# The opening of a fused attention and expert kernel: loads in another order, queries of tile 0 before the value weights are split

**Profiler page.** How to read it: one execution, slowest core, us unless ns; L and a number is a source line. 1 busy time by engine, 2 the same in 40 slices (tenths; PEclk the granted TensorE clock), 3 DMA queues, 4 the chain that set the end, 5 groups by cost and what they waited for, 6 DMA issues and landing times.

```text
span 1768.1 us, 26485 instructions
## 1 busy us (share of the span) xinstructions
PE 1626.4 (92%) x8992; PEld 1105.3 (63%) x8992; DVE 903.0 (51%) x2080; ACT 830.5 (47%) x1017; POOL 572.2 (32%) x829
## 2 busy tenths in 40 slices
PE   5989999899898899988988899999999999999887
PEld 4753347633476334763336777778888888888775
DVE  5875339953399433894447657562212212212356
ACT  2567745577455775557764333332222222222354
POOL 0004420144300443005444343554344434434100
PEclk9989999999999999999999999999999999999998
DMA  9210000400003000032016354434897887785697
GB/s 361 68 48 1 0 1 1 87 10 0 2 1 84 13 0 0 1 84 54 10 30 170 140 187 150 161 140 154 244 232 203 221 243 202 201 266 131 167 250 173
DMA packets 89052, 198.57 MB, mean 112 GB/s; under 512 B 13055, under 2 KB 13183, under 8 KB 87024
## 3 DMA queue, kind: packets, MB, share of 16 engines
q1 hardware_dynamic: 61424, 135.52, 22.3%
q0 software_dynamic: 27520, 61.61, 17.0%
HBM read 130.25 MB, written 77.79 MB: 118 GB/s over the span
## 4 chain that ended last, share of the span: by engine, by line
PE 58%; DVE 20%; issue 8%; ACT 7%; DMA 5%; POOL 1%; SPq 0%; DVEq 0%; ACTq 0%; POOLq 0%
PE ps_att L448 13%; PE ps_att L423 7%; PE ps_ffn L69 6%; PE ps_ffn L71 6%; PE ps_ffn L70 6%; PE ps_ffn L1344 6%; DMA acc<-y,tok_tab 3%; PE ps_ffn L1355 3%; ACT probs L512 3%; DVE ss L697 2%; PE ps_att L69 2%; PE ps_att L461 2%; PE ps_att L71 2%; PE ps_att L70 2%; DVE stats_f L1507 1%
## 5 line engine op out<-in xcount | busy, mean ns | idle before, releaser
L512 ACT ACTIVATE probs<-ps_att,tau_sb 128x1024 f32<-128x1024 f32 (+1 forms) x320 | 339.0, 1116 | 118.3 <-PE ps_att L423 117.9
L335 POOL TENSOR_TENSOR probs<-probs,tri 128x128 f32<-128x128 f32 x512 | 227.0, 467 | 369.8 <-ACT probs L512 367.9
L448 PE MATMUL ps_att<-probs,v_now 128*33 128x512 f32 (+3 forms) x1536 | 282.7, 497 | 0.4
L796 DVE COPY sums<-ps_att 33x512 f32<-33x512 f32 x128 | 87.9, 687 | 223.5 <-PE ps_att L448 221.5
L423 PE MATMUL ps_att<-qT,kT 128*128 (+4 forms) x768 | 166.8, 338 | 32.8 <-ACT probs L512 24.5
L69 PE MATMUL ps_ffn<-hT_now,weights 128*128 128x512 f32 x384 | 174.5, 454 | 15.6 <-DVE prod_sh L1542 10.1
L1172 POOL DMA_INDIRECT tok<-pair,cell x128 | 134.2, 1048 | 128.3 <-DVE cell L1599 91.7
L448 PEld LDWEIGHTS ps_att<-probs,v_now 128*33 128x33 f32 x1536 | 77.2, 112 | 154.5 <-issue 128.4
L69 PE MATMUL ps_att<-weights,hT_hi 128*128 128x512 f32 x384 | 164.5, 428 | 7.9 <-issue 5.3
L1216 POOL DMA_INDIRECT acc<-y,tok_tab x64 | 101.3, 1582 | 214.8 <-DMA acc<-y,tok_tab 150.3
L423 PEld LDWEIGHTS ps_att<-qT,kT 128*128 (+1 forms) x768 | 62.3, 99 | 165.8 <-issue 108.4
(11 more groups left out here) (190 smaller groups left out, 2867.4 us busy)
## 6 DMA issues: line engine op xcount, KB each, us to landing
w_gu<-in_L_ffn_Wg SPq DMA_DIRECT2D x64, 256.0 KB, 3.0
w_gu<-in_L_ffn_Wu SPq DMA_DIRECT2D x64, 256.0 KB, 3.4
w_d<-in_L_ffn_Wd SPq DMA_DIRECT2D x64, 256.0 KB, 4.2
hT<-hT_route SPq DMA_DIRECT2D x7, 2048.0 KB
hT_now<-hT POOLq DMA_DIRECT2D x7, 2048.0 KB, 11.0
xb<-in_L_attn_x SPq DMA_DIRECT2D x4, 2048.0 KB, 11.0
out<-att POOLq DMA_DIRECT2D x16, 512.0 KB, 6.0
h<-h_sh SPq DMA_DIRECT2D x8, 1024.0 KB, 5.2
```

What stands on the lines that cost most here:

```text
L335: last = pool.tensor_tensor(block_at, block_at, tri[:], ALU.mult)
L448: last = pe.matmul(ps[s * ODD:s * ODD + VW, BANK_SUM + f, col:col + n * P], v_now[:, slot, s, kb, :], probs[:, (2 * g + s) % GROUPS, at:at ...
L512: act.activation(probs[:, i % GROUPS, 0:width], ps[:, (i % 2) * GB:(i % 2 + 1) * GB, :].rearrange("p a b -> p (a b)")[:, 0:width], ACT.Exp ...
L796: dve.tensor_copy(sums[rows, f * BANK:(f + 1) * BANK], ps[rows, BANK_SUM + f, :]).then_inc(sums_done, 1)
```

**Timings so far.**

| | us |
|---|---|
| median of 3 runs | 1769.26 (1762.76 to 1774.24) |
| the profiled execution | 1769.8, its span 1768.1 |
| mean granted TensorE clock | 0.968 of full speed |
| TensorE busy | 1626.4 (92%) |
| VectorE busy | 903.0 (51%) |
| ScalarE busy | 830.5 (47%) |
| GpSimd busy | 572.2 (32%) |
| data moved | 198.57 MB, 112 GB/s in the mean |

**Computes.**

```python
h = layernorm(x)
q, k, v = (l2norm(heads(h @ w.T)) for w in (wq, wk, wv))      # w: 512 x 512
p = softmax(causal(q @ k.T * tau))
x = x + layernorm((p @ v) * nu)
h = layernorm(x)
# router: top 4 of 64 experts, capacity 128; 2 shared experts on all tokens
x = x + layernorm(experts(h) + shared(h))
```

**Modification.** Batch 0 is loaded in two parts: two tiles of x ahead of the weights, six behind them. The LayerNorm of the first two tiles is made on their own, ahead of the weights; the statistics, the root and the shift of the other six follow behind the last weights and the first window's start. TensorE transposes the query and key weights, then tile 0, and computes the queries of tile 0; then it transposes the value weights, and goes on with the keys and values. The value weights use banks 3 to 6, so that banks 0 to 2 are free for the window. The scaling of tau is moved behind the LayerNorm of the six tiles. Batch 0 of TensorE's program stands by itself ahead of the loop. The rest of the projections and the attention stay as they were.

```diff
+        def w_bank(i):
+            return i if i < WB else i - WB + 3
...
         w_load = [sem(f"w_load{n}") for n in range(3)]
-        x_in = sem("x_in")
+        x_first, x_in = sem("x_first"), sem("x_in")
+        first_ve, first_root, dve_first = sem("first_ve"), sem("first_root"), sem("dve_first")
         norm_out, x_copied, h2_stored = sem("norm_out"), sem("x_copied"), sem("h2_stored")
...
         WB = 8
+        SOON = 2
+        W_BEFORE = 2 * KC
         tail = {}
         def sync(sp):
-            sp.dma_start(xb[:], x_v[0]).then_inc(x_in, DMA)
+            sp.dma_start(xb[:, 0:SOON, :], x_v[0][:, 0:SOON]).then_inc(x_first, DMA)
             for n, w in enumerate((wq, wk, wv)):
                 sp.dma_start(wraw[:, n], w.rearrange("(o p) c -> p o c", p=P)).then_inc(w_load[n], DMA)
+            sp.dma_start(xb[:, SOON:, :], x_v[0][:, SOON:]).then_inc(x_in, DMA)
             sp.dma_start(tau_sb[:, 0:1], tau.partition_broadcast(P)).then_inc(load, DMA)
...
-            for n in range(3):
+            def weights(n):
...
                     i = n * KC + kc
-                    pe.wait_ge(wt_free, i + 1)
+                    if i >= WB:
+                        pe.wait_ge(wt_free, w_bank(i) + 1)
                     for o in range(KC):
-                        last = pe.transpose(ps[:, i % WB, o * P:(o + 1) * P],
+                        last = pe.transpose(ps[:, w_bank(i), o * P:(o + 1) * P],
                                             wraw[:, n, o, kc * P:(kc + 1) * P], ident[:])
                     last.then_inc(wt_psum, 1)
-            pe.wait_ge(wt_free, WB + 3 * KC)
-            def first_transposes(b):
+            for n in range(2):
+                weights(n)
+            def first_transposes(b, first=False):
+                if first:
+                    pe.wait_ge(wt_free, 1)
                 pe.wait_ge(h_ready, b * TB + 1)
...
-            def batch(b, last_batch):
+            def batch(b, last_batch, first=False):
                 def wait_read(use):
...
                 def window(w):
+                    opening = first and w == 0
                     uses = list(windows[w])
...
                     for n in range(3):
+                        if opening and n == 1:
+                            weights(2)
+                        if opening:
+                            pe.wait_ge(wt_free, (n + 1) * KC)
                         for kc in range(KC):
...
                                 last.then_inc(qk_ready, 1)
-                            if kc % 2 and uses:
+                            if kc % 2 and uses and not (opening and n < 2):
                                 transposes(uses.pop(0))
...
-            first_transposes(0)
-            with pe.Fori(0, NB - 1) as b:
+            first_transposes(0, first=True)
+            batch(0, False, first=True)
+            with pe.Fori(1, NB - 1) as b:
                 batch(b, False)
...
-                if first:
-                    hi_part(b, 0)
                 for w in range(TB + 2):
...
                         hi_part(b, w + 1)
+                    if first and w == 0:
+                        ln_sqrt(0, 0)
                     if 0 <= t < TB:
...
                         ln_sqrt(1, b - 1)
+                if first:
+                    act.wait_ge(tau_ready, 1)
                 for j in range(PAIRS if last else PEELED):
...
-            ln_sqrt(0, 0)
+            act.wait_ge(first_ve, 1)
+            act.activation(root[:, 0, 0:SOON], ve[:, 0, 0:SOON], ACT.Sqrt).then_inc(first_root, 1)
             for i in range(3 * KC):
                 n, kc = divmod(i, KC)
+                if i == W_BEFORE:
+                    hi_part(0, 0)
                 act.wait_ge(wt_psum, i + 1)
-                act.copy(wT_hi[:, kc, n * C:(n + 1) * C], ps[:, i % WB, :]).then_inc(wt_hi, 1)
-            act.wait_ge(tau_ready, 1)
+                act.copy(wT_hi[:, kc, n * C:(n + 1) * C], ps[:, w_bank(i), :]).then_inc(wt_hi, 1)
             batch(0, True, False)
...
         def vector(dve):
-            dve.sem_inc(wt_free, WB)
             dve.sem_inc(qkv_free, 2)
...
-            def ln_rstd(steps, n, b):
+            def ln_rstd(steps, n, b, tiles=slice(0, TB)):
                 dve.wait_ge(ln_root[n], b + 1)
-                newton_sqrt(steps, ve[:, n, :], root[:, n, :], rstd[:, n, :])
-                steps.link(dve.tensor_scalar(rstd[:, n, :], rstd[:, n, :], 0.5, None, ALU.mult))
-                steps.link(dve.reciprocal(rstd[:, n, :], rstd[:, n, :]))
+                newton_sqrt(steps, ve[:, n, tiles], root[:, n, tiles], rstd[:, n, tiles])
+                steps.link(dve.tensor_scalar(rstd[:, n, tiles], rstd[:, n, tiles], 0.5, None, ALU.mult))
+                steps.link(dve.reciprocal(rstd[:, n, tiles], rstd[:, n, tiles]))
                 assert steps.n == LN_STEPS
...
+            class FirstBatch:
+                def __init__(self):
+                    self.steps = Steps(dve, dve_x, 0, LN_STEPS)
+                def soon(self):
+                    dve.wait_ge(x_first, DMA)
+                    steps = Steps(dve, dve_first)
+                    steps.link(ln_stats(xb, range(SOON)))
+                    for t in range(SOON):
+                        last = dve.bn_aggr(mv[:, 0, t, :], stats[:, t, 0, :])
+                    steps.link(last)
+                    dve.tensor_scalar(ve[:, 0, 0:SOON], mv[:, 0, 0:SOON, 1], LN_EPS, None, ALU.add).then_inc(first_ve, 1)
+                    dve.wait_ge(first_root, 1)
+                    part = rstd[:, 0, 0:SOON]
+                    newton_sqrt(steps, ve[:, 0, 0:SOON], root[:, 0, 0:SOON], part)
+                    steps.link(dve.tensor_scalar(part, part, 0.5, None, ALU.mult))
+                    steps.link(dve.reciprocal(part, part))
+                    ln(xb, 0, range(SOON), h_ready)
+                def stats(self):
+                    dve.wait_ge(x_in, DMA)
+                    self.steps.link(ln_stats(xb, range(SOON, TB)), dve_held)
+                    for t in range(SOON, TB):
+                        last = dve.bn_aggr(mv[:, 0, t, :], stats[:, t, 0, :])
+                    self.steps.link(last)
+                    dve.tensor_scalar(ve[:, 0, SOON:], mv[:, 0, SOON:, 1], LN_EPS, None, ALU.add).then_inc(ln_ve[0], 1)
+                def rest(self):
+                    ln_rstd(self.steps, 0, 0, slice(SOON, TB))
+                    ln(xb, 0, range(SOON, TB), h_ready)
...
                 if first:
-                    lo_part(b, 0)
+                    first_ln.stats()
                 else:
...
                         lo_part(b, w + 1)
+                    if first and w == 0:
+                        first_ln.rest()
+                        take_tau()
                     if 0 <= t < TB:
...
-            first_ln = FirstLN(0)
-            first_ln.stats()
-            first_ln.rest(2)
-            steps = Steps(dve, dve_setup)
-            dve.wait_ge(load, LOADS * DMA)
-            dve.tensor_scalar(tau_sb[:, 1:2], tau_sb[:, 0:1], QK_SCALE ** -2, None, ALU.mult)
-            steps.link(dve.tensor_scalar(tau_sb[:, 2:3], tau_sb[:, 0:1], -1.0, None, ALU.mult))
-            dve.tensor_tensor(tau_sb[:, 2:3], tau_sb[:, 2:3], tau_sb[:, 0:1], ALU.min).then_inc(tau_ready, 1)
+            def take_tau():
+                steps = Steps(dve, dve_setup)
+                dve.wait_ge(load, LOADS * DMA)
+                dve.tensor_scalar(tau_sb[:, 1:2], tau_sb[:, 0:1], QK_SCALE ** -2, None, ALU.mult)
+                steps.link(dve.tensor_scalar(tau_sb[:, 2:3], tau_sb[:, 0:1], -1.0, None, ALU.mult))
+                dve.tensor_tensor(tau_sb[:, 2:3], tau_sb[:, 2:3], tau_sb[:, 0:1], ALU.min).then_inc(tau_ready, 1)
+            first_ln = FirstBatch()
+            first_ln.soon()
             for i in range(3 * KC):
                 n, kc = divmod(i, KC)
+                if i == W_BEFORE:
+                    lo_part(0, 0)
                 dve.wait_ge(wt_hi, i + 1)
-                dve.tensor_tensor(wT_lo[:, kc, n * C:(n + 1) * C], ps[:, i % WB, :],
+                dve.tensor_tensor(wT_lo[:, kc, n * C:(n + 1) * C], ps[:, w_bank(i), :],
                                   wT_hi[:, kc, n * C:(n + 1) * C].bitcast(F32), ALU.subtract).then_inc(wt_free, 1)
-            ln(xb, 0, range(2, TB), h_ready)
             batch(0, True, False)
```

**Effect.** The kernel now needs 0.71% less time.

| | before | after |
|---|---|---|
| median of 7 runs, us | 1762.82 (1759.86 to 1774.24) | 1753.79 (1747.73 to 1756.24) |
| ratio, 95% interval | | 0.9929 (0.9910 to 0.9948) |
| profiled execution, span | 1769.8, 1768.1 | 1750.8, 1749.0 |
| window 0 starts, us | 28.72 | 16.13 |
| square of tile 2 of batch 0 starts (end of window 2) | 59.42 | 49.61 |

By the ratio, over all runs, the gain is 12.5 us of 1762.8 (9.2 to 15.9); the two medians alone are 9.0 us apart. The two profiled executions are 19.1 apart; 6.6 of these lie in the last row.

The account below looks back on a forecast made before the run. The prediction took the opening chain, then a never-idle TensorE, as the bound: window 0 starts 13.2 us earlier, value transposes return some 2, leaving 10.9 us gained at window 2, so 1769.3 becomes 1758 us, between 1750 and 1765.

Parts of the forecast that it names:

- What the opening waits for: Before window 0: first TensorE work waits for wq behind all of x; wq lands near 7.9 us, window 0 starts near 15.5.
- The strongest way to the other side: First two windows: TensorE, starting earlier, stays at the lower clock; 72 matmuls pay 0.2 us more each, 14.4 us, giving 1772.
- My sum: Windows 0 and 1: sixteen value transposes add some 2 us inside window 0, bringing window 1 from 39.5 to about 28.3.
- What the value weights cost inside window 0: Window 0: the sixteen value transposes now stand inside it and give back some 2 us.
- VectorE ahead of the weights: Opening before: the chain waits for all loads, then twelve weight subtractions and shifts of six tiles, then tile 0's split.
- VectorE's debt: Window 2: VectorE owes six tiles' statistics (3.6 us), root chain (1.1), shifts (2.7); window 2 waits for tile 0's values, 37.5.
- returns nothing more: Behind window 2: VectorE needs about 9.6 us of each 10.9 us window, so it catches up and the 10.9 us gain stays.
- from there TensorE is never idle: From window 0's start at 28.72 us on: the end moves by the opening's gain, less what later waits return.
- the peeled batch as a small cost of fetching: TensorE's batch 0 ahead of its loop: adds instructions to fetch, little, as fetch queues carried 1.4 MB at 400 GB/s.

**Why the prediction held, and where a step of it failed.**

The main cause of the measured gain, 12.5 us (9.2 to 15.9) by the ratio 0.9929, is the shorter opening: behind it every square of batch 0 from tile 2 on starts 9.8 us earlier (59.42 to 49.61 us for tile 2; 9.2 and 10.1 earlier at tile 6 in two further traces with this opening). The 9.8 us add up from three parts: 3.8 from the earlier arrival of wq, 4.1 from the work that VectorE no longer does ahead of the weights, 1.9 from a low clock that TensorE no longer falls into. A second cause is a part of the diff that has nothing to do with the opening: TensorE's batch 0 stands ahead of its loop, and one pass boundary of 3.7 us is gone. Together 13.5; at the start of the last stage, behind all attention, 12.5 (1234.4 to 1221.9) and 13.1 in a second trace are left; between them the gain shrinks to 9.3 at the first square of batch 2, and the batches scatter by up to 3 us from trace to trace. The medians of the runs are 9.0 us apart, less than the two causes together.

- **What the opening waits for.** The prediction had wq land at 7.9 instead of 12.05, and window 0 start at 15.5. Measured: 8.28 and 16.13. The earlier loads are one of the two large terms: with the six tiles of x put back ahead of the weights the square of tile 6 came 4.7 us later, half of the opening's gain; wq itself landed at 12.52 there, 4.2 later.
- **The low clock.** The strongest way to the other side was 72 matmuls at 0.43 us each, 1772 us in all. They took 0.23 from the second on, at a granted clock of 1.00. The level goes with what TensorE did before: in the kernel before it had stood still for 4.1 and 2.6 us with four transposes between, the clock of 28 to 32 us was 0.50, which is 1.2 of 2.4 GHz; with TensorE fed useless transposes in these stretches it stayed at 1.00, and every square of batch 0 started 1.9 us earlier. My sum had carried the slow matmuls over into the new window 0 (10.8 us long before, plus 2), and had left out a wait at window 1 (0.86 us idle for the low part of tile 1); these errors and the 0.6 by which window 0 began late nearly cancelled, by luck: window 1 started at 27.85 where I had 28.3.
- **What the value weights cost inside window 0.** I charged 2 us for moving them there and expected the order to bring window 0 forward. Both happened and cancelled: with all weights ahead of tile 0 window 0 began at 20.49, 4.4 later, yet tile 2's square only 1.1 later (50.71), and with TensorE kept busy in that order 0.1 later (49.72). So queries before value weights bring about 1 us, and only because TensorE's clock does not fall in that order. The part of the change that its name speaks of last is worth little by itself; the loads and VectorE's order are worth most.
- **VectorE ahead of the weights.** The prediction read the opening of the kernel before as a wait for all loads, then the split of the weights and the six shifts. The last load cost VectorE only 0.28 us (17.47 to 17.75); until then it had been at the LayerNorm of all eight tiles. It began to split weights at 18.08 us, 6.0 behind the arrival of wq; in the changed kernel at 10.03, 1.75 behind. What this is worth shows in two kernels with all weights ahead of tile 0 and TensorE kept busy in both, one with the old loads and LayerNorm, one with the new: the square of tile 6 starts at 101.13 and 93.33 us. Of these 7.8 us wq's arrival (11.88 and 8.22) gives 3.7; 4.1 are left for VectorE's order.
- **VectorE's debt.** I had it begin the head lengths of tile 0 at 31.5, take the values at 37.5 and hold window 2 until then. Measured: 31.82, 37.87, and window 2 at 38.02. This was the best step. The root chain of six tiles, put at 1.1, took 1.0 (27.71 to 28.72). That VectorE "returns nothing more" behind it missed by 0.5 us: the gain was 10.3 at window 2 (48.32 to 38.02) and 9.8 behind it. More came back later, in the attention of batch 0: from its first to its last score matmul it is 119.0 us where before had 117.3 (118.1 to 119.4 in the seven traces with the new LayerNorm, 117.1 to 118.1 in the three with the old), so that 8.3 us of gain are left at its end, 7.4 in the second trace of the changed kernel. Why is not known. With four shifts and the scaling of tau moved to later windows, 1.2 us came back for good.
- **The failed step: "from there TensorE is never idle", and the peeled batch as a small cost of fetching.** By the page of before TensorE was busy 1626.4 of 1768.1 us; of the 142 us between these only 20 lie ahead of window 0. Most of the rest, waits inside the attention for ScalarE's exponentials among them, moved along with the work and cost the forecast nothing. But TensorE was also idle for 2.6 and 2.7 us at the first projections of batches 1 and 2, at the end of each pass of its loop, in the trace that I had. With batch 0 alone put ahead of the loop, and the opening untouched, the pause at batch 1 went and the kernel took 1759.2 instead of 1769.1 us (ratio 0.9938 to 0.9975). Between the same two instructions at that boundary it took 2.73 instead of 6.40 us: the pause, and a spell at 1.2 GHz behind it (granted clock 0.52 from 251 to 254 us). The sign of the term was wrong: a saving of 3.7, not a small cost. The boundary that is left, ahead of batch 2, takes more than in the kernel before: with its pause and its slow matmuls (eleven instead of six) it costs 5.8 and 5.2 us in the two traces of the changed kernel against 3.8, counted to the end of the window behind it against the boundary ahead of batch 3, where there is no pause. That takes part of the gain back. So the forecast of the whole time held in part by luck, a gain that it had left out standing in for one that came out smaller.
- **The total.** 11.3 us were forecast (1769.3 to 1758) and 12.5 measured by the ratio, 9.0 by the medians; the opening gave 9.8 where I had 10.9, the boundary 3.7 where I had nothing. The time, 1753.8, is within 1750 to 1765, though four runs more put before itself at 1762.8 instead of 1769.3.

The Trainium skill says in "Runtime: NRT & Kernel Launch", "Instruction fetch mechanics", that instructions are fetched sequentially and that a taken branch to code outside the current window of two pages forces a fetch before execution goes on. The pause at the jump back agrees, with 2.6 to 3.3 us in each of the nine traces with a loop over batches on TensorE. That the pause is the fetch itself no run here shows. The section's preference for full unrolling held in part: without the loop the pause at the projection went, and pauses of 2.54 and 1.81 us came at the first scores of batches 1 and 2.

Open: why those pauses stand at the first scores; why the runs with the peeled batch are faster by at least 4.4 us where the trace shows 3.7; and the 6.6 us by which the last stretch of the one trace of before is longer than in the changed kernel. The last two may be one: the 13 runs of before beside the peeled kernel lie at 1760.3 to 1765.9 and at 1769.1 to 1771.0, nine of the peeled kernel's own ten at 1757.5 to 1760.5 and one at 1768.2, and the trace of before, of 1769.8, is of the upper kind. No run shows it. Within VectorE's 4.1 us the two-tile LayerNorm and the scaling of tau, for which VectorE waited 0.28 us in before (17.75), were not tried apart.

**What to carry to other kernels.**

Before an opening is reordered, list its loads by who needs them first: moving 1.5 MB behind 3 MB gave half of this opening's gain. Then see what the engine that takes these loads is still busy with when they land: putting off the LayerNorm of six tiles gave some 4 us, the order of queries and value weights behind it 1 us. Follow marks through the trace (the same instruction of every tile and batch) rather than whole times: they separate 1 us where runs scatter by 10, and they show at once a part of the gain that comes from elsewhere. Look through the whole trace, too, for idle time put down to "issue" where a loop pass ends: here such a place cost 3.7 to 5.8 us.

**What the runs showed of the hardware.**

- A jump back at the end of a long pass of TensorE's loop (one batch) went with a pause of TensorE of 2.6 to 3.3 us, in every trace that has it, with nothing in the profile that it waited for; the next six to eleven matmuls of 512 columns then ran at 0.43 us instead of 0.23, at a granted clock of 0.50 to 0.54 over the 3 us behind the pause.
- In the kernel before, transposes of the identity into an unread bank, 2.6 and 2.4 us of them inside waits of 4.1 and 2.6 us, kept the granted clock at 1.00 and brought 1.9 us.
- An idle stretch of 2.2 us on TensorE behind 5.6 us of dense transposes left the clock at 1.00 (the changed kernel); 2.3 and 1.4 us with four transposes between lowered it to 0.57 in the 4 us behind (all weights first).
